# Values stationary in the second attention, with the softmax sums taken on GpSimd and VectorE

**Trace summary.** How to read it: one execution, slowest core, us unless ns; L and a number is a source line. 1 busy time by engine, 2 the same in 40 slices (tenths; PEclk the granted TensorE clock), 3 DMA queues, 4 the chain that set the end, 5 groups by cost and what they waited for, 6 DMA issues and landing times.

```text
span 309.4 us, 11990 instructions
## 1 busy us (share of the span) xinstructions
PE 282.3 (91%) x4744; PEld 237.5 (77%) x4744; DVE 233.5 (75%) x663; ACT 197.3 (64%) x425; POOL 105.2 (34%) x170
## 2 busy tenths in 40 slices
PE   8984996999999999999999999999999798989893
PEld 8863875879878887888788879877986686867672
DVE  0748366498979797989798898979897877475873
ACT  2772666366757675767576767676575756798654
POOL 4005031343252426242533443434323224112535
PEclk9996899699999999999999999999999799999997
DMA  6860009100010001000000100010000000531311
GB/s 218 167 160 2 2 23 287 47 2 2 21 47 0 0 17 42 0 16 20 23 0 17 42 0 0 17 42 0 0 17 17 3 2 27 207 112 45 129 54 51
DMA packets 18441, 14.53 MB, mean 47 GB/s; under 512 B 5640, under 2 KB 15920, under 8 KB 18416
## 3 DMA queue, kind: packets, MB, share of 16 engines
q1 hardware_dynamic: 17008, 13.25, 14.5%
q10 hardware_dynamic: 1280, 0.75, 1.1%
q0 software_dynamic: 128, 0.20, 0.2%
HBM read 8.94 MB, written 1.57 MB: 34 GB/s over the span
## 4 chain that ended last, share of the span: by engine, by line
PE 62%; DVE 11%; issue 11%; ACT 5%; DMA 5%; POOL 5%; DVEq 0%; SPq 0%; ACTq 0%; POOLq 0%
PE TR L1271 9%; PE AV L1036 7%; PE AV L1037 5%; PE AV L1038 5%; PE G L1110 4%; PE G L1044 4%; DMA rel_scratch<-rel 3%; PE TR L1044 3%; PE AV L1242 3%; PE TR L1306 3%; PE SC L1089 2%; DVE mx L713 2%; ACT s L343 2%; PE G L1121 2%; POOL rs L597 2%
## 5 line engine op out<-in xcount | busy, mean ns | idle before, releaser
L590 POOL TENSOR_TENSOR p<-s,rc 128x512 f32<-128x512 f32 x32 | 33.4, 1044 | 33.5 <-DVE rc L695 33.5
L325 ACT ACTIVATE Y<-AV 128x512 f32<-128x512 f32 x48 | 28.6, 597 | 20.3 <-PE AV L1038 19.1
L1271 PE MATMUL TR<-wo,at 128*64 128x128 f32 x512 | 32.5, 279 | 3.5 <-issue 2.8
L1271 PEld LDWEIGHTS TR<-wo,at 128*64 128x64 f32 x512 | 28.3, 138 | 6.3 <-ACT at L427 3.2
L612 POOL TENSOR_TENSOR rs<-ve,half 128x1 f32<-128x1 f32 x16 | 8.8, 550 | 69.8 <-DVE ve L859 69.8
L406 ACT ACTIVATE pt<-TR 128x512 f32<-128x512 f32 x32 | 17.5, 595 | 23.5 <-PE TR L1044 23.5
L576 POOL TENSOR_TENSOR kbd<-ktb,headmask 128x256 f32<-128x256 f32 x32 | 19.0, 613 | 33.1 <-DVE s L718 33.1
L1036 PE MATMUL AV<-xhi,whi 128*128 128x256 f32 x96 | 30.0, 313 | 0.1
L1037 PE MATMUL AV<-xlo,whi 128*128 128x256 f32 x96 | 26.9, 280 | 0.0
L1038 PE MATMUL AV<-xhi,wlo 128*128 128x256 f32 x96 | 26.9, 280 | 0.0
L1044 PE MATMUL G<-ident,s 128*128 128x128 f32 x128 | 19.5, 285 | 4.2 <-ACT s L343 4.0
(11 more groups left out here) (197 smaller groups left out, 757.1 us busy)
## 6 DMA issues: line engine op xcount, KB each, us to landing
wsel<-w SPq DMA_DIRECT2D x14, 257.0 KB, 2.4
xt_in<-in_xT SPq DMA_DIRECT2D x7, 192.0 KB, 2.4
ctxt<-in_ctxT SPq DMA_DIRECT2D x8, 128.0 KB, 2.3
xk<-in_x SPq DMA_DIRECT2D x8, 128.0 KB, 2.0
w<-in_W SPq DMA_DIRECT2D x1, 1024.0 KB
wsel<-in_W2T SPq DMA_DIRECT2D x1, 1024.0 KB
out_x<-x SPq DMA_DIRECT2D x16, 64.0 KB, 1.5
w<-in_Wq SPq DMA_DIRECT2D x2, 256.0 KB, 4.1
```

What stands on the lines that cost most here:

```text
L325: A(Y[:, :, u, :], y_bank(u).rearrange("p (a t) -> p a t", a=2), ACT.Copy).then_inc(s["y_sb"], 1)
L590: pl.tensor_tensor(p1[:, js, :, :].rearrange("p j b k -> p (j b) k"), s1[:, js, :, :].rearrange("p j b k -> p (j b) k"), rc1[:, js, :].rea ...
L1271: last = mm(TR[b * S:(b + 1) * S, 0, 0:D], at[:, j // 4, j % 4, b, :], wo[:, 4 * (j // 4 ^ b) + j % 4, :], start=(j == 0), stop=(j == J - 1))
```

**Timings so far.**

| | before |
|---|---|
| time, median of 3 runs (lowest to highest) | 309.98 us (306.96 to 312.7) |
| time of the profiled execution, its span | 311.18 us, 309.4 us |
| granted TensorE clock, mean | 0.967 |
| TensorE matmul busy | 282.3 us (91%) |
| VectorE busy | 233.5 us (75%) |
| ScalarE busy | 197.3 us (64%) |
| GpSimd busy | 105.2 us (34%) |
| the chain that ended last | TensorE 62%, VectorE 11%, issue 11%, ScalarE 5%, DMA 5%, GpSimd 5% |

**Computes.**

```python
# 1: attention, 16 heads of 64, relative position bias
scores = einsum('bhqd,bhkd->bhqk', q, k) + bias          # 64 x 64 a head
x = layernorm(x + (softmax(scores) @ v) @ Wo)
# 2: attention on ctx, 16 heads of 8, windows of 32 that see the window before
q, k, v = query @ W_q.T + b_q, ctx @ W_k.T + b_k, ctx @ W_v.T + b_v
bk, bv = look_around(k, 0.0), look_around(v, 0.0)         # window 0 sees zeros as padding
sim = where(causal & valid & kmask, bq @ bk.T * d**-0.5, finfo.min)
x = layernorm(x + (softmax(sim) @ bv) @ W_o.T + b_o)
# 3: one of 8 experts for each sequence, chosen by the last token
x = layernorm(x + 0.3 * (expert(x) @ Wo + bo))
```

**Modification.** The value product is turned round: the values of each head pair lie as blocks of 16 columns with zeros around them and are stationary, 32 columns at a time for four column tiles, and the transposed exponentials move, 64 columns at a time. Its result is heads by tokens. The column of ones is gone: GpSimd adds the exponentials of the 64 keys to 32 and then to 16, VectorE sums these, takes the reciprocal and copies it 8 times for each head, and TensorE transposes that. ScalarE copies the product from PSUM, and VectorE multiplies it by the transposed reciprocals, into the operand of the output product. The output product moves behind the second scores; the residual of the second attention moves behind the first mask, and its statistics behind the second. At the start the bias goes to DRAM for 16 queries of each head instead of 64 and is read back in four pieces, and the first projection unit moves behind the first transposes. For the last tile VectorE sums the full exponentials.

```diff
-VW = XD + 1
+QB = 16
-        vbd = sb("vbd", [P, 2, 2, J, 2 * VW])
+        vbd = sb("vbd", [P, 2, 2 * RG, RG, 2 * XD])
-        scratch = nc.dram_tensor("rel_scratch", (H, S, NREL), F32).ap()
+        scratch = nc.dram_tensor("rel_scratch", (H, QB, NREL), F32).ap()
...
-            sp.dma_start(bias[0:S, :, :, :].rearrange("p j a k -> p (j a) k"),
-                         bass.AP(scratch.tensor, S - 1, [[NREL - 1, S], [S * NREL, H], [1, S]])
-                         ).then_inc(s["c_bias"], 16)
+            for g in range(S // QB):
+                sp.dma_start(bias[g * QB:(g + 1) * QB, :, :, :].rearrange("p j a k -> p (j a) k"),
+                             bass.AP(scratch.tensor, S - 1 - g * QB, [[NREL - 1, QB], [QB * NREL, H], [1, S]])
+                             ).then_inc(s["c_bias"], 16)
...
-            def ot_out(t):
-                act.wait_ge(s["ot_ps"], t + 1)
-                A(ot[:, :], G[:, 1, 0:P], ACT.Copy).then_inc(s["ot_sb"], 1)
+            def pv_out(t):
+                act.wait_ge(s["pv2_ps"], t + 1)
+                A(on[:, :], G[:, 0, 0:P], ACT.Copy).then_inc(s["on_ok"], 1)
...
+            def fold2(t):
+                pool.wait_ge(s["s2_exp"], 2 * t + 2)
+                pl.tensor_tensor(s2h[:, :, :], s2[:, :, 0:S // 2], s2[:, :, S // 2:S], ALU.add).then_inc(s["s2_half"], 1)
+                pool.wait_ge(s["s2_half"], t + 1)
+                need(pool, s["s2_sum"], 2 * t)
+                pl.tensor_tensor(s2q[:, :, :], s2h[:, :, 0:S // 4], s2h[:, :, S // 4:S // 2], ALU.add
+                                 ).then_inc(s["s2_quart"], 1)
...
                 key_block(t, c, q)
+                if prev:
+                    fold2(t - 1)
...
+            def quarter_sum(t):
+                dve.wait_ge(s["s2_quart"], t + 1)
+                v.tensor_reduce(sm2[:, :], s2q[:, :, :], axis=AX, op=ALU.add).then_inc(s["s2_sum"], 2)
+
+            def recip2(t):
+                dve.wait_ge(s["s2_sum"], 2 * t + 2)
+                dve.wait_ge(s["corr_ok"], t + 1)
+                v.tensor_tensor(den[:, :], sm2[:, :], corr[:, :], ALU.add).then_inc(s["den_ok"], 1)
+                dve.wait_ge(s["den_ok"], t + 1)
+                v.reciprocal(rcs[:, :], den[:, :]).then_inc(s["rcs_ok"], 1)
+                dve.wait_ge(s["rcs_ok"], t + 1)
+                v.tensor_copy(rc2[:, :, :], rcs[:, :].unsqueeze(2).broadcast_to([P, H, XD])).then_inc(s["rc2_ok"], 1)
+
             def out_norm(t):
-                dve.wait_ge(s["pv2_ps"], t + 1)
-                dve.wait_ge(s["corr_ok"], t + 1)
-                o = G[:, 0, 0:H * VW].rearrange("p (h w) -> p h w", h=H)
-                v.tensor_tensor(den[:, :].unsqueeze(2), o[:, :, XD:VW], corr[:, :].unsqueeze(2), ALU.add
-                                ).then_inc(s["den_ok"], 1)
-                dve.wait_ge(s["den_ok"], t + 1)
-                v.reciprocal(rc2[:, :], den[:, :]).then_inc(s["rc2_ok"], 1)
-                dve.wait_ge(s["rc2_ok"], t + 1)
-                v.tensor_tensor(on[:, :, :], o[:, :, 0:XD], rc2[:, :].unsqueeze(2).broadcast_to([P, H, XD]), ALU.mult
-                                ).then_inc(s["on_ok"], 1)
+                dve.wait_ge(s["on_ok"], t + 1)
+                dve.wait_ge(s["rct_ps"], t + 1)
+                v.tensor_tensor(ot[:, :], G[:, 1, 0:P], on[:, :], ALU.mult).then_inc(s["ot_ok"], 1)
...
                 if prev:
-                    out_norm(t - 1)
+                    quarter_sum(t - 1)
+                    recip2(t - 1)
...
                 if prev:
-                    residual2(t - 1, 1 - c)
+                    out_norm(t - 1)
                 mask2(t, 0)
                 if prev:
-                    statistics2(t - 1)
+                    residual2(t - 1, 1 - c)
                 mask2(t, 1)
                 if prev:
+                    statistics2(t - 1)
                     variance2(t - 1)
...
             def pv2(t, c):
                 pe.wait_ge(s["pt2_sb"], 2 * t + 2)
-                for m in range(J):
-                    for b in range(2):
-                        last = mm(G[b * S:(b + 1) * S, 0, m * 2 * VW:(m + 1) * 2 * VW], pt2[:, m, b * S:(b + 1) * S],
-                                  vbd[:, c, b, m, :], start=True, stop=True)
+                for b in range(2):
+                    for odd in range(2):
+                        for g in range(RG):
+                            last = mm(G[g * 32:(g + 1) * 32, 0, b * S:(b + 1) * S],
+                                      vbd[:, c, RG * b + g, 2 * odd:2 * odd + 2, :].rearrange("p a d -> p (a d)"),
+                                      pt2[:, 2 * g + odd, b * S:(b + 1) * S], start=(odd == 0), stop=(odd == 1))
...
-            def out_transpose(t):
-                pe.wait_ge(s["on_ok"], t + 1)
-                nc.tensor.transpose(G[:, 1, 0:P], on[:, :, :].rearrange("p h d -> p (h d)"), ident[:, :]
-                                    ).then_inc(s["ot_ps"], 1)
+            def scale_transpose(t):
+                pe.wait_ge(s["rc2_ok"], t + 1)
+                nc.tensor.transpose(G[:, 1, 0:P], rc2[:, :, :].rearrange("p h d -> p (h d)"), ident[:, :]
+                                    ).then_inc(s["rct_ps"], 1)
...
-                if fill and not odd:
+                if fill and not odd and prev:
                     pe.wait_ge(s["xlo_ok"], q + 2)
-                    if prev:
-                        pe.wait_ge(s["on_ok"], t - 1)
+                    pe.wait_ge(s["on_ok"], t - 1)
                     y_unit(q + 1, 0)
                 transposes(TR, lambda j: p1[:, j, :, :].rearrange("p b k -> p (b k)"), p1_ready, s["pt1_ps"])
...
                 if fill and not odd:
+                    if not prev:
+                        pe.wait_ge(s["xlo_ok"], q + 2)
+                        pe.wait_ge(s["kt_sb"], q + 1)
+                        y_unit(q + 1, 0)
...
-                if prev:
-                    out_transpose(t - 1)
                 between(3)
                 if prev:
-                    out_product(t - 1)
+                    scale_transpose(t - 1)
...
                     last.then_inc(s["s2_ps"], 1)
+                if prev:
+                    out_product(t - 1)
```

More of the change, by code:

```diff
@@ L138, in build @@
         xbk = sb("xbk", [P, 1])
-        xbv = sb("xbv", [P, S])
+        xbv = sb("xbv", [P, P])
         xbo = sb("xbo", [P, D])
@@ L171, in build @@
         kbd = sb("kbd", [P, 2, RG, S])
-        vbd = sb("vbd", [P, 2, 2, J, 2 * VW])
+        vbd = sb("vbd", [P, 2, 2 * RG, RG, 2 * XD])
         s2 = sb("s2", [P, H, S])
-        mx2, corr, den, rc2 = (sb(n, [P, H]) for n in ("mx2", "corr", "den", "rc2"))
+        mx2, sm2, corr, den, rcs = (sb(n, [P, H]) for n in ("mx2", "sm2", "corr", "den", "rcs"))
+        rc2 = sb("rc2", [P, H, XD])
+        s2h, s2q = sb("s2h", [P, H, S // 2]), sb("s2q", [P, H, S // 4])
         pt2 = sb("pt2", [P, J, P])
-        on = sb("on", [P, H, XD])
+        on = sb("on", [P, P])
         ot = sb("ot", [P, P])
@@ L212, in build @@
             z1_ok st1_ok mv1_ok ve1_ok rs1_ok x1_ok x1b_ok x1t_ps x1t_sb q_ps q_ok
-            s2_ps s2_in s2_mx s2_sub s2_exp pt2_ps pt2_sb pv2_ps corr_ok den_ok rc2_ok on_ok ot_ps ot_sb wox_ps
+            s2_ps s2_in s2_mx s2_sub s2_exp pt2_ps pt2_sb pv2_ps s2_sum s2_half s2_quart corr_ok den_ok rcs_ok rc2_ok on_ok rct_ps ot_ok wox_ps
             z2_ok st2_ok mv2_ok ve2_ok rs2_ok x2_ok x2_keep x2t_ps x2t_sb
@@ L465, in step @@
                 if prev:
-                    ot_out(t - 1)
+                    pv_out(t - 1)
                 unit_out(3)
@@ L474, in _ @@
             act.wait_ge(s["rel_sb"], 1)
-            act.dma_start(scratch.rearrange("h (r i) n -> (h r) i n", i=S // RB),
-                          rel[:, :].unsqueeze(1).broadcast_to([P, S // RB, NREL])).then_inc(s["c_relst"], 16)
+            act.dma_start(scratch.rearrange("h (r i) n -> (h r) i n", i=QB // RB),
+                          rel[:, :].unsqueeze(1).broadcast_to([P, QB // RB, NREL])).then_inc(s["c_relst"], 16)
             for n in range(4):
@@ L487, in _ @@
             A(wvhi[:, :], wvr, ACT.Copy).then_inc(s["wv_hi"], 1)
-            act.wait_ge(s["c_bias"], 16)
+            act.wait_ge(s["c_bias"], 16 * (S // QB))
             for side in range(2):
@@ L528, in _ @@
             choose(8)
-            ot_out(NT - 1)
+            pv_out(NT - 1)
             gelus(7)
@@ L563, in _ @@
             pool.wait_ge(s["memset_done"], 2)
[L564 to L568, removed]
             pool.wait_ge(s["c_small"], 176)
@@ L705, in mask2 @@
                 need(dve, s["pt2_ps"], 2 * t)
+                need(dve, s["s2_half"], t)
                 v.tensor_tensor(s2[:, heads(hh), :].rearrange("p (g h) k -> p g h k", g=2),
@@ L724, in value_block @@
                     rows = slice(par * S, (par + 1) * S)
[L725 to L728, removed]
+                    v.tensor_tensor(vbd[rows, c, :, 0:RG:RG - 1, par * XD:(par + 1) * XD],
+                                    G[rows, 1, 0:D].rearrange("p (n m d) -> p n m d", n=2 * RG, m=2),
```

(51 more changed lines are left out.)

**Forecast.** The prediction took a chain of waits alternating between TensorE and VectorE, about 29.3 us a pair of tiles, as the bound. It summed -2.5 - 5.1 - 2 + 4, 5.6 us less: about 304.5 us, range 298.5 to 310.

**After the run.** New time over old: 1.022, so slower.

The kernel after takes 315.42 us (median of 4 runs, 314.95 to 316.11), against 309.62 us for the kernel before (4 runs, 306.96 to 312.7): 1.022 times, 95% interval 1.015 to 1.029. It is slower by 5.8 us where 5.6 us less was forecast; that it is slower is clear of the noise, whether by more than 2% is not. The ratio compares fast runs with fast runs and is not the quotient of the two medians, which is 1.019. The profiled execution took 316.11 us, its span is 314.3 us; its mean granted clock was 0.980, against 0.967 before, so a lower clock is not the reason.

A forecast was written before the change was run, and what follows sets the result against it.

The forecast's parts named there:

- GpSimd's folds fall in its long idle time: On GpSimd, second attention: the folds, some 1.6 us a tile, fit into its idle time and add nothing to the sum.
- The start: Before the loop: smaller bias store through DRAM saves 1.2 us, first transposes ahead of a projection another 1.3 us.
- The value product with the values stationary: On TensorE, second attention: the value product falls from 0.89 to 0.55 us of chain, 15 times 0.34, 5.1 us less.
- VectorE's new work: On VectorE: quarter sum and spread copy, about 0.6 us a tile, nearly free in the 1.0 us wait for the query product.
- The later residual and statistics of the second attention: At the head of each pair: residual after the first mask, statistics after the second, add about 0.6 us, 4 us in all.
- the output product moved into a gap: On TensorE: the output product behind the second scores saves about 0.3 us a pair, 2 us in all.
- The prediction's way to the other side: Value products gain nothing, weight loads binding them; the later residual holds VectorE and TensorE 1.1 us at each head: about 315 us.

**Why the prediction was wrong.**

The forecast was 5.6 us less; the kernel became 5.8 us slower by the medians, 6.8 by the ratio of runs made side by side (1.0219). The main cause is the two additions on GpSimd that fold the exponentials of 64 keys to 16, 1.3 and 0.7 to 1.1 us a tile. While one of them runs, an instruction of VectorE that falls beside it can last until it ends, and those that were caught stand on VectorE's way to the first layer norm. With the folds left out and the rest kept (the softmax denominators are then a constant) the kernel took 307.48 us, 0.9955 of the kernel before; with them 1.0219: 0.0264 of 309 us, or 8.2 us. The folds alone, added to the kernel before with their result unused, made it 11.0 us slower.

- "GpSimd's folds fall in its long idle time", so the sum put them at nothing: this is the step that failed. GpSimd did have the time; VectorE did not. VectorE's padding correction of the second attention, 16 elements a partition and 0.22 us, took 1.38 us when a fold had begun, in odd tiles, and the second subtraction of the maxima in the first attention took 1.23 instead of 0.68 us in even ones. By the trace the first residual, its statistics, GpSimd's root and the transpose on TensorE follow in turn, and TensorE's wait there rose from 2.1 to 14.4 us. A pair of tiles holds 1.71 us of this stretch and is 1.29 us longer than without the folds. Moving the correction to a place where GpSimd is idle, with all else kept, took 0.23 us off a pair: the subtraction was then caught in every tile. The folds were also longer than the forecast had them, 2.2 us a tile instead of 1.6.
- The start (the bias table through DRAM with a quarter of the rows, and the first transposes ahead of a projection), forecast at 2.5 us less: right in kind. The new start alone on the kernel before gave 0.9893 of its time, 3.3 us less (interval 1.1 to 5.5 us).
- The value product with the values stationary, forecast at 0.34 us less in 15 tiles, 5.1 us: this is the second step that failed, not by its size but by what was made of it. TensorE's stretch from the product ahead of it to the unit behind it did become 0.31 us shorter a tile, 2.79 to 2.48 us, but without the folds a pair of tiles still took 29.78 us, not less than the 29.33 us of the kernel before with the new start. TensorE waited for VectorE's first layer norm instead, 6.2 us without the folds where it had been 2.1. The term counted TensorE's time as the path's, at a place where VectorE was done no earlier. No run has the value product without the rest of the second attention's change, so its own share stays open.
- VectorE's new work (the sum of the quarters and the copy that spreads each reciprocal over 8 columns), forecast at about 0.6 us a tile and nearly free in a wait of 1.0 us a tile for the query product: the sum took 0.37 us, the copy 0.63 where the forecast left about 0.2. The copy ends with a product on GpSimd that was there before; where GpSimd is idle it takes 0.23 us. The wait was used up, 15.5 to 2.7 us in all.
- The later residual and statistics of the second attention, forecast at 4 us more, and the output product moved into a gap, 2 us less: the two together were to cost 2 us, and a cost of the new order as a whole is not what the runs show. With the old order put back in the kernel after it took 321.64 us, 6 us more, and by its trace TensorE then waits for the copied reciprocals and the scaled operand. That run also moves the transpose of the reciprocals, and no run changes the order alone, so the two terms have no price of their own. Part of the delay is there: TensorE's weight loads waited 4.6 us for that residual, over eight tiles, instead of 3.3, and its matmuls 3.1 us instead of nothing, with the folds and without them. The prediction's way to the other side, value products that gain nothing and a residual that holds up the head of each pair, gave about 315 us; that this is near the measured time is luck, as the folds were not in it.

By the ratios, of 309 us: the start -3.3 us, the folds +8.2 us, the rest of the second attention's change +1.9 us, together +6.8 us. The forecast had -2.5, nothing and -3.1 us for the three. What the 1.9 us consists of was not tried, and the intervals of the two ratios behind it (0.9927 to 0.9984 and 0.9822 to 0.9964) overlap; the traces do show a loss. Without the folds the interval between the first layer norms of the last two tiles is still 16.64 us, with the new start alone 14.81 us; there the small steps on VectorE that choose an expert stand behind the sum of the quarters and the copy, and start 1.89 us after the layer norm before them instead of 1.03, which is 0.86 of the 1.83 us.

The chain of waits named GpSimd for 20% of the span. Read alone, that would say that the folds are on the path because someone waits for their result. Nobody did: VectorE had no idle time ahead of the sum that reads them (0.0 us), and GpSimd waited 41.4 us for VectorE before its next instruction. A VectorE instruction that grows when it falls beside one of GpSimd and ends with it, and is short where it does not, is held back while it runs and does not wait for data. That what holds it back is the port is not visible in a record.

The Trainium skill, SBUF — State Buffer, section "Who interferes with whom", states it as an exclusive lock on the ports that the two engines share, which the loser waits out in full. The correction that ends with the fold (172.40 and 172.37 us) agrees.

**What to carry to other kernels.**

Idle time of GpSimd is free only if VectorE does not, in that stretch, run an instruction on the path that it can hold back: here a copy (0.23 to 0.69 us), a tensor_scalar (0.22 to 1.38) and a subtraction with two inputs from SBUF (0.68 to 1.23), but not the maxima beside the same folds. List VectorE's instructions beside the place of the new one, and charge each that can be caught with the rest of GpSimd's instruction, as an upper bound (here 1.29 of 1.71 us a pair reached the loop). When a term of a sum shortens one engine on a path that alternates, count it only as far as the next wait for the other engine. And when an instruction is moved out of the way, look at who stands there next.

**What the runs showed that was not expected.**

- A blocked instruction of VectorE was let in between the two folds, some 0.07 us apart (the first ends at 172.37, the second begins at 172.44, the correction ends at 172.40). With two memsets in their place, whose records follow without a gap, the correction's record lasted until both were over, 2.07 to 2.15 us. That record is not what the memsets cost: the two maxima behind the correction ran inside it, and the subtraction behind them came only 0.8 us later than in the kernel before.
- GpSimd pays too: the second fold took 0.73 us beside VectorE's maxima and 1.08 us beside its subtractions.
- The correction touches 16 elements a partition, and lost more in all (3.6 to 11.6 us) than the subtraction of 512 (20.6 to 25.4 us): how long a caught instruction lasts was set by GpSimd's, not by its own size.
